# An expert stage in three banks, its weights loaded three pieces at a time

## The edit

- Gate and up are cut into three thirds of 256 columns each, side by side: one product of 512 columns fills one bank with a third of gate and the same third of up.
- Silu, the product with up, the turn of h and the split of h are done by thirds, between the products.
- The last product, down, is begun after the turn of the next block's rows, with one third of h at a time.
- A piece has 1024 columns (512 KB), an expert 18 of them. One load brings three pieces (1.5 MB) into one of two slots; a slot is loaded anew when its third piece has been split. A partition's part of a load is 12 KB in one run.
- The first two loads are issued in `route`, before the expert stage.
- The table of silu is loaded ahead of the stage.

```diff
-FC, FH = F // P, F // 2
+FC = F // P
+THIRDS = 3
+FT = F // THIRDS
-PIECE = 768
+PIECE = 1024
 PIECES = WCOLS // PIECE
-MP = PIECES // 3
+TPC = DC * 2 * FT // PIECE
+GUP = THIRDS * TPC
 RAW = 6
-XFIRST = 5
-AHEAD = 6
+PER = 3
+SLOTS = RAW // PER
@@ route, block.sync
+            for g in range(SLOTS):
+                sp.dma_start(m.slot[g], weights[0, g]).then_inc(w.raw_in[g], 16)
@@ experts
+        turned_at = [m.ps[:, bank, 0:2 * P] for bank in (3, 0, 3)]
...
             with sp.Fori(1, E) as e:
-                for q in range(PIECES):
-                    sp.wait_ge(lo_done, e * PIECES + (q - RAW + 1))
-                    sp.dma_start(m.raw[q % RAW], weights[bass.ds(e, 1), q].rearrange("o p n -> (o p) n")
-                                 ).then_inc(raw_in[q % RAW], 16)
+                for g in range(PIECES // PER):
+                    sp.wait_ge(lo_done, e * PIECES + (g - SLOTS + 1) * PER)
+                    sp.dma_start(m.slot[g % SLOTS], weights[bass.ds(e, 1), g].rearrange("o p q n -> (o p) q n")
+                                 ).then_inc(w.raw_in[g % SLOTS], 16)
@@ block.tensor
+            def gate_up(i):
+                for c in range(DC):
+                    for a, b in PARTS:
+                        mm = nc.tensor.matmul(m.ps[:, i, :], m.xT[a][:, c, :], m.third[i][b][:, c, :],
+                                              start=(c == 0 and (a, b) == PARTS[0]),
+                                              stop=(c == DC - 1 and (a, b) == PARTS[-1]))
+                mm.then_inc(gu_done, 1)
+
+            def turn_h(k, i):
+                pe.wait_ge(h_ready, k * THIRDS + (i + 1))
+                for s in range(2):
+                    c = 2 * i + s
+                    mm = nc.tensor.transpose(turned_at[i][:, s * P:(s + 1) * P], m.ex[:, c * P:(c + 1) * P], m.ident[:])
+                mm.then_inc(h_turned, 1)
+
+            def down(k, i):
+                pe.wait_ge(hhi_ready, k * THIRDS + (i + 1))
+                for part, (a, b) in enumerate(PARTS):
+                    if part == 2:
+                        pe.wait_ge(hT_ready, k * THIRDS + (i + 1))
+                    for c in (2 * i, 2 * i + 1):
+                        for half in range(2):
+                            mm = nc.tensor.matmul(m.ps[:, 4 + half, :], m.hxT[a][:, c, :],
+                                                  m.down[b][:, c, half * 512:half * 512 + 512],
+                                                  start=(c == 0 and part == 0), stop=(c == FC - 1 and part == 2))
                 return mm
...
                     pe.wait_ge(xT_ready, k * 2 + 2)
-                    pe.wait_ge(lo_done, e * PIECES + MP)
-                    for i in range(2):
-                        product([m.ps[:, i, 0:FH]], m.xT, m.gate, range(DC), FH, at=i * FH).then_inc(gu_done, 1)
-                    pe.wait_ge(lo_done, e * PIECES + 2 * MP)
-                    for i in range(2):
-                        product([m.ps[:, 2 + i, 0:FH]], m.xT, m.up, range(DC), FH, at=i * FH).then_inc(gu_done, 1)
+                    pe.wait_ge(lo_done, e * PIECES + TPC)
+                    gate_up(0)
+                    pe.wait_ge(taken, k + 2)
+                    pe.wait_ge(lo_done, e * PIECES + 2 * TPC)
+                    gate_up(1)
+                    turn_h(k, 0)
+                    pe.wait_ge(lo_done, e * PIECES + 3 * TPC)
+                    gate_up(2)
+                    turn_h(k, 1)
                     pe.wait_ge(gathered, k * 16 + 32)
-                    turn_x(0, XFIRST)
+                    turn_x()
                     pe.wait_ge(hot_ready, k + 3)
-                    pe.wait_ge(silu_ready, k * 2 + 2)
                     make_list()
...
-                    pe.wait_ge(lo_done, e * PIECES + 3 * MP)
+                    pe.wait_ge(lo_done, e * PIECES + PIECES)
                     pe.wait_ge(y_ready, k * 2 + 2)
...
+                    down(k, 0)
+                    turn_h(k, 2)
+                    down(k, 1)
+                    down(k, 2).then_inc(down_done, 1)
@@ block.scalar (VectorE follows with low, times_up and low_h in the same places)
+            nc.scalar.preload_act_table(ACT.Silu)
+            def high(e, *pieces):
+                for q in pieces:
+                    act.wait_ge(w.raw_in[q // PER % SLOTS], e * (16 * PIECES // RAW) + 16 * (q // RAW) + 16)
+                    nc.scalar.activation(piece(m.whi, q), m.raw[q % RAW], ACT.Copy).then_inc(hi_done, 1)
+            def silu(k, i):
+                act.wait_ge(gu_done, k * THIRDS + (i + 1))
+                nc.scalar.activation(m.ex[:, i * FT:(i + 1) * FT], m.ps[:, i, 0:FT], ACT.Silu).then_inc(silu_ready, 1)
+            def keep_h(k, i):
+                act.wait_ge(h_turned, k * THIRDS + (i + 1))
+                nc.scalar.activation(m.hxT[0][:, 2 * i:2 * i + 2, :], pair(turned_at[i]),
+                                     ACT.Copy).then_inc(hhi_ready, 1)
             def block_work(k, more, e):
-                act.wait_ge(gu_done, k * 4 + 2)
+                silu(k, 0)
                 if more:
-                    for q in range(AHEAD):
-                        high(e + 1, q)
-                for half in range(2):
-                    nc.scalar.activation(m.ex[:, half * FH:(half + 1) * FH], m.ps[:, half, 0:FH],
-                                         ACT.Silu).then_inc(silu_ready, 1)
+                    high(e + 1, 0, 1, 2, 3)
+                silu(k, 1)
+                keep_h(k, 0)
                 if more:
-                    for q in range(AHEAD, MP):
-                        high(e + 1, q)
-                act.wait_ge(h_turned, k + 1)
-                nc.scalar.activation(m.hxT[0][:, 0:4, :], m.ps[:, 0, :].rearrange("p (c n) -> p c n", c=4),
-                                     ACT.Copy).then_inc(hhi_ready, 1)
+                    high(e + 1, 4, 5, 6, 7)
+                silu(k, 2)
+                keep_h(k, 1)
+                keep_x(k + 1)
+                act.wait_ge(listed, k + 3)
                 take_list()
...
                 if more:
-                    for q in range(MP, MP + AHEAD):
-                        high(e + 1, q)
-                keep_x(k + 1)
+                    high(e + 1, 8, 9)
+                keep_h(k, 2)
                 if more:
-                    for q in range(MP + AHEAD, 2 * MP):
-                        high(e + 1, q)
+                    high(e + 1, 10, 11)
...
                 if more:
-                    for q in range(2 * MP, 3 * MP):
-                        high(e + 1, q)
+                    high(e + 1, *range(GUP, PIECES))
@@ kernel: weights laid out on the host as [expert, load, partition, piece of 3, 1024]
+    gate_up = np.stack([np.asarray(L0_ffn_w_gate), np.asarray(L0_ffn_w_up)], axis=1).reshape(
+        E, 2, THIRDS, FT, TPC, DC // TPC, P).transpose(0, 2, 4, 6, 5, 1, 3).reshape(E, GUP, P, PIECE)
+    down = np.asarray(L0_ffn_w_down).reshape(E, D, FC, P).transpose(0, 2, 3, 1)
+    pieces = arr(np.concatenate([gate_up, down], axis=1).reshape(E, PIECES // PER, PER, P, PIECE).transpose(0, 1, 3, 2, 4))
```

More of the change, by code:

```diff
@@ L60 @@
 WCOLS = 3 * DC * F
-PIECE = 768
+THIRDS = 3
+FT = F // THIRDS
+PIECE = 1024
 PIECES = WCOLS // PIECE
-MP = PIECES // 3
+TPC = DC * 2 * FT // PIECE
+GUP = THIRDS * TPC
 RAW = 6
-XFIRST = 5
-AHEAD = 6
+PER = 3
+SLOTS = RAW // PER
+SCRATCH = 8192
 PADROWS = P
 EPS = 1e-5
+LATE = RAW * PIECE + 3 * D + F + T * P // 2 + D + 2 * F
 ROWS = {}
@@ L147, in placed @@
         return nc.alloc_sbuf_tensor_at(name, [P, n], F32R, offset=at)
[L149 to L152, removed]
     m.whi = placed("whi", arena_at, WCOLS)
     m.wlo = placed("wlo", arena_at + 4 * WCOLS, WCOLS)
-    m.gate, m.up, m.down = zip(matrices(m.whi), matrices(m.wlo))
+    q = TPC * PIECE
+    m.third = [[v[:, i * q:(i + 1) * q].rearrange("p (c f) -> p c f", c=DC) for v in (m.whi, m.wlo)]
+               for i in range(THIRDS)]
+    m.down = [v[:, GUP * PIECE:].rearrange("p (c d) -> p c d", c=FC) for v in (m.whi, m.wlo)]
     late_at = (nc.sbuf_base + 31) // 32 * 32
-    late = sb("late", [P, 11648])
+    late = sb("late", [P, LATE])
     lat = [ROWLEN]
@@ L189, in memory @@
     m.h = sb("h", [P, T, DB])
[L190 to L196, removed]
+    m.raw = [late[:, i * PIECE:(i + 1) * PIECE] for i in range(RAW)]
+    m.slot = [late[:, i * PER * PIECE:(i + 1) * PER * PIECE].rearrange("p (q n) -> p q n", q=PER) for i in range(SLOTS)]
+    at = RAW * PIECE
+    m.xg = late[:, at:at + D]
+    m.ex = late[:, at + D:at + D + F]
+    m.yo = late[:, at + D + F:at + 2 * D + F]
+    at += 2 * D + F
+    m.oh = late[:, at:at + T * P // 2].bitcast(BF16).rearrange("p (t s) -> p t s", t=T)
+    at += T * P // 2
+    m.xT = [placed(f"xT{i}", late_at + 4 * (at + i * D), D)[:, :].rearrange("p (c n) -> p c n", c=DC)
             for i in range(2)]
-    m.hxT = [placed(f"hxT{i}", late_at + 4 * (part + 2 * D + i * F), F)[:, :].rearrange("p (c n) -> p c n", c=FC)
```

(144 more changed lines are left out.)

## The computation

```python
N, D, E, F, TOP_K = 1250, 1024, 64, 768, 8
scores = softmax(x @ gate_w.T)
topk_w, topk_ids = top_k(scores, TOP_K)          # 10000 pairs of row and expert
topk_w = topk_w / (topk_w.sum(-1) + 1e-20)
for e in range(E):                                # rows sorted by expert
    g, u = xs[e] @ w_gate[e].T, xs[e] @ w_up[e].T # 1024 -> 768 each
    y[e] = (silu(g) * u) @ w_down[e].T            # 768 -> 1024
out = x + sum over the 8 experts of topk_w * y
```

## Baseline

| | before |
|---|---|
| time, median of 3 runs | 4667.02 us (4660.06 to 4700.41) |
| span of the profiled execution | 4695.4 us |
| busy: TensorE, VectorE, ScalarE, GpSimd | 4232.7, 2583.5, 2056.4, 773.6 us |
| weight splits, 1536 each: ScalarE, VectorE | 1223.0 us (846 ns each), 1386.7 us (953 ns each) |
| weight loads | 1536 of 384 KB, median 4.7 us from issue to landing |
| queue of these loads, over the span | 648.17 MB, 40.2% of 16 DMA engines (343 GB/s while busy) |
| queue of gather and scatter | 118.38 MB, 10.8% |
| table loads of ScalarE on the line of the weight split | 63, 80.8 us |

### One profiled run, no edit

The page is one execution under the profiler, slowest core; times in us unless marked ns, Lnnn a source line. Parts: engine busy times, 40 slices in busy tenths (PEclk is TensorE's granted clock), DMA queues, the critical chain, the costliest instruction groups (busy, mean ns, idle before and its releaser), DMA issues.

```text
span 4695.4 us, 76741 instructions
## 1 busy us (share of the span) xinstructions
PE 4232.7 (90%) x24933; PEld 3689.2 (79%) x24934; DVE 2583.5 (55%) x4186; ACT 2056.4 (44%) x3196; POOL 773.6 (16%) x1114
## 2 busy tenths in 40 slices
PE   3899988889894899999999999999999999999999
PEld 3699838855442788988888899888989888888888
DVE  3232238832566565565565554766564556666664
ACT  3222100001100565565565554666555556666663
POOL 0000000000000222222222222222222222222222
PEclk7999959999897999999999999999999999999999
DMA  2011000000221686686686665878675667778774
GB/s 70 25 37 37 12 32 0 0 14 0 98 66 55 197 267 206 197 272 215 195 264 198 209 216 169 275 229 263 209 246 168 226 197 235 261 255 271 254 261 135
DMA packets 271796, 767.37 MB, mean 163 GB/s; under 512 B 29801, under 2 KB 33249, under 8 KB 271593
## 3 DMA queue, kind: packets, MB, share of 16 engines
q1 hardware_dynamic: 239190, 648.17, 40.2%
q0 software_dynamic: 32544, 118.38, 10.8%
HBM read 699.05 MB, written 67.39 MB: 163 GB/s over the span
## 4 chain that ended last, share of the span: by engine, by line
issue 35%; DMA 19%; POOLq 8%; POOL 6%
DMA out<-late,idx 19%; POOLq L1574 4%; POOL late L1579 2%; POOL meta L1571 2%; POOL meta L1573 1%; POOLq L1578 1%; POOLq L1599 1%; POOLq L1570 1%; POOLq L1568 1%; POOL meta L1567 0%; POOLq L1592 0%; POOLq L1597 0%; POOLq L1602 0%; POOLq L1595 0%; POOLq L1603 0%
## 5 line engine op out<-in xcount | busy, mean ns | idle before, releaser
L1485 DVE TENSOR_TENSOR wlo<-late,whi 128x768 fp32r<-128x768 f32 x1536 | 1386.7, 953 | 730.9 <-ACT whi L1413 726.2
L1363 PE MATMUL ps<-whi,xT 128*128 128x384 f32 x6848 | 1760.0, 335 | 2.1 <-DVE xT L1502 2.1
L1413 ACT ACTIVATE whi<-late 128x768 fp32r<-128x768 f32 x1536 | 1223.0, 846 | 219.4 <-DMA late<-in_weights 192.0
L1363 PEld LDWEIGHTS ps<-whi,xT 128*128 128x128 f32 x6848 | 1239.8, 188 | 6.9 <-issue 2.8
L1363 PE MATMUL ps<-wlo,xT 128*128 128x384 f32 x3424 | 1146.2, 335 | 0.0
L1363 PE MATMUL ps<-whi,hxT 128*128 128x512 f32 x2568 | 845.1, 404 | 29.6 <-ACT hxT L1437 28.3
L1363 PEld LDWEIGHTS ps<-wlo,xT 128*128 128x128 f32 x3424 | 643.7, 188 | 4.0
L1363 PEld LDWEIGHTS ps<-whi,hxT 128*128 128x128 f32 x2568 | 496.5, 193 | 162.2 <-ACT hxT L1437 59.6
L1363 PE MATMUL ps<-wlo,hxT 128*128 128x512 f32 x1284 | 519.3, 404 | 0.0
L1515 DVE TENSOR_TENSOR late<-ps,late 128x384 f32<-128x384 f32 x214 | 113.3, 554 | 404.3 <-PE ps L1363 285.2
L1453 ACT ACTIVATE late<-ps,meta 128x512 f32<-128x512 f32 x214 | 135.3, 683 | 397.0 <-PE ps L1363 396.8
(11 more groups left out here) (242 smaller groups left out, 4652.2 us busy)
## 6 DMA issues: line engine op xcount, KB each, us to landing
late<-in_weights SPq DMA_DIRECT2D x1536, 384.0 KB, 4.7
arena<-in_wqkv SPq DMA_DIRECT2D x48, 256.0 KB, 2.6
arena<-in_x POOLq DMA_DIRECT2D x10, 500.0 KB, 9.1
out<-arena SPq DMA_DIRECT2D x10, 500.0 KB
xn<-arena SPq DMA_DIRECT2D x10, 500.0 KB
arena<-in_wout SPq DMA_DIRECT2D x1, 4096.0 KB, 22.2
late<-in_rows SPq DMA_DIRECT2D x1, 3125.0 KB
arena<-in_x SPq DMA_DIRECT2D x6, 500.0 KB
```

The lines of the kernel that those rows point to most:

```text
L1363: mm = nc.tensor.matmul(o, left[i][:, c, :], right[j][:, c, at + half * width:at + (half + 1) * width], start=(first and c == chunks[0] an ...
L1413: nc.scalar.activation(piece(m.whi, q), m.raw[q % RAW], ACT.Copy).then_inc(hi_done, 1)
L1485: nc.vector.tensor_tensor(piece(m.wlo, q), m.raw[q % RAW], piece(m.whi, q).bitcast(F32), ALU.subtract).then_inc(lo_done, 1)
```

## Expected

TensorE was taken to bind about 77 expert-stage blocks, and weight loading and splitting about 30. Sum: 4667 - 50 (first kind) + 15 (one-block experts) - 10 (early loads), about 4620 us, between 4540 and 4720.

## Measured

Change in run time: +5.5%.

| | before | after |
|---|---|---|
| time, median of 4 runs | 4678.12 us (4660.06 to 4700.41) | 4943.25 us (4914.89 to 4950.81) |
| ratio (the medians alone give 1.0567) | | 1.0549, 95% interval 1.0498 to 1.0600 |
| profiled execution: time, span | span 4695.4 us | 4946.09 us, 4944.0 us |

What follows compares the result with a forecast made beforehand.

Steps and rivals of the forecast that it cites:

- The first kind is TensorE's own work almost without gaps: Expert-stage blocks following another of the same expert, 27.68 us each: TensorE binds, so 77 blocks gain 0.8 us each, 62 us.
- ScalarE waits for whole groups of three pieces between two silus: Deduction in the first kind of block, for weights arriving in threes: only 50 of the 62 us gained are kept.
- The saving on products, with silu between them: First kind of block: 72 products of 512 columns save 0.6 us, silu and turning h between products perhaps 0.2 more.
- 34 to 36 us: Expected time of a one-block expert's block, 35.23 us before: no gain, perhaps 15 us lost over 30 blocks.
- three turns of a slot: Weight loads of a one-block expert: 4.6 us transfer, about 2 latency, 4.8 splitting; three turns need about 34 us.
- The strongest counter-case: Two slots stretch one-block experts to 38.5 us, 30 times 4 us lost, about 4730 us; slower by over 1% given 0.18.
- TensorE is not what binds here: Blocks of one-block experts: silu's wait of 4.2 us goes, but weight loading and splitting set the time.
- no gain: Blocks of one-block experts stay at 34 to 36 us, perhaps 15 us lost over 30 blocks.
- 27.5 us of weights: Weight queue in a one-block expert: 9.4 MB at 343 GB/s take 27.5 us, without latency.
- Loading the first weights during routing saves about 10 us: Start of the expert stage: first weight loads issued during routing take about 10 us off the total.

## Afterwards

### Why the prediction was wrong

It said 4620 us, in a range from 4540 to 4720; the kernel took 4943.25, against 4678.12 before. The main cause is the load form: weights brought three pieces at a time into two slots come too late. With the same new order of work and one piece a load into six buffers the kernel took 4501.7 us. So the load form costs 442 us, and the rest of the change gains about 194 (4502 against 4696 for the kernel before, timed beside it). An expert of one block gives 18 splits of weights to that one block. Over the 28 such blocks the DMA engines were busy 78% of the time while ScalarE and VectorE waited for weights, against 96% with single pieces. Three pieces a load put alone into the old order cost about the same, 460 us.

The blocks are told apart below as the one block of a one-block expert (28), the first (35) or the last (35) block of an expert with several, and those between (8); their times are distances between the ends of successive blocks.

- "The first kind is TensorE's own work almost without gaps", said of 77 blocks that were to gain 0.8 us each, is the step that failed worst. It was read from the kernel before, where loads were fast enough to hide. That ScalarE waits for whole groups of three pieces between two silus was seen, but put at 12 us in all (62 - 50). The 35 first blocks begin while six of the expert's 18 pieces are still to be split, in program order ahead of silu, and the load that brings the last three is issued only about when the block begins (from 1.2 us before to 0.9 us after). They went from 27.33 to 31.46 us, 145 us lost. With the turn of h moved behind all products of gate and up, and the loads unchanged, these blocks took 26.41 us: the wait stands exactly there. The 35 last blocks, counted with the same gain, gained nothing (27.70 to 27.74 us).
- The saving on products, with silu between them, was sized right: 0.8 us a block forecast, 0.90 measured (27.34 to 26.44), but only in the 8 blocks that neither take in nor wait for weights.
- "34 to 36 us" for a one-block expert was mis-sized, though the mechanism, three turns of a slot, was right: they took 38.38, 109 us lost over 28 of them where the sum had 15. The strongest counter-case named 38.5, without a working for it, and reached 4730 us, since it left the first blocks out. A turn was put at 11.4 us, from 4.6 of transfer, 2 of latency and 4.8 of splitting. In one such expert three turns measured 13.7, 11.1 and 13.4 us, 12.7 on average: 7.5 for the load, from the last split before it to the first split after it, and 5.2 for the splitting, which in one turn stood behind a silu and the evacuations of h and x.
- "TensorE is not what binds here" was right of the kernel before, but "no gain" did not follow from it. These blocks kept the DMA engines busy for 32.2 of 34.49 us: 28.1 for weights and 4.1 for gather and scatter, which the forecast's 27.5 us of weights left out. With six buffers of 512 KB they took 30.33 us, with the engines again busy almost throughout: 24.9 for weights and 4.2 for the rest. So the gain came from less time on the DMA engines: weights moved at 372 instead of 346 GB/s while busy, and 9.24 instead of 9.74 MB of them fell into the block. Which edit brought this, larger pieces and buffers or silu ahead of the splits, was not tried. Nor was a third: the 168 table loads that ScalarE made in the stage before (63 and 105 on two lines, 215.5 us) are one after, and the forecast had no term for them.
- "Loading the first weights during routing saves about 10 us" did not show: TensorE's first product of the stage started at 1538.43 us, against 1541.59 before, after a wait for the gathered rows in both kernels.
- The clock was not in the sum. An idle TensorE of 3.20 us was followed by 5.8 us at the lower of its two levels, so a wait of 3.2 us cost one first block 6.1. The Trainium skill, "TensorE: Matmul & The Clock Gate", section "HAM oscillation — how this bites in real kernels", says that waits for DMA between stretches of products drop the clock, so that the next stretch starts slow; the trace agrees, with a granted clock of 0.50 behind the wait and 1.00 before it, though here TensorE waited for h, and h for silu behind the weight splits.

What makes the load form dear was taken apart in steps. Single loads issued only when three buffers were free took 4597.18 us, so late release costs 95 us. Three pieces a load in runs of 4 KB took 4865.90 us, so 269 us go to one load in place of three; that its pieces become usable only when all have landed is the likely reason, not separated from how such a load is queued. The last 77 us belong to the runs of 12 KB; why they hurt is open. The Trainium skill, "DMA: Bandwidth & Descriptors", section "Bandwidth", advises loads of 1 MiB or more for three quarters of the peak, from single transfers issued by GpSimd. For the rate alone the trace agrees in direction: 343 GB/s while busy with 384 KB loads, 357 with 512 KB, 373 with 1 MB and 370 with 1.5 MB, though the runs per partition grew with them. For the time it does not: with several loads in flight, 512 KB loads took 4502 us and 1.5 MB loads 4943.

### What to carry to other kernels

Count a buffer's whole turn, from issue through landing of the last byte to the last use, against the time in which its share must arrive. Here the same memory cut into more, smaller pieces kept the queue full, even at a lower rate while busy. Before pricing a wait that moves earlier in an engine's order, list every block that reaches it with work from the block before still queued on the engine it waits for. When a change has two parts, run each alone: here the new order with single loads was worth 4%, and the load form on the old order cost 10%.

### What was unexpected of the hardware

- With loads, slots and order kept, runs of 12 KB per partition moved faster while busy than runs of 4 KB (370 against 363 GB/s: 648.10 MB in 35.4% of 4944.0 us and in 36.6% of 4884.0 us), yet the kernel with runs of 4 KB was faster, 4865.90 against 4943.25 us. With them the first blocks of an expert gained 1.4 us each and the last ones 0.9, while one-block experts lost 0.7. The cause is not settled.
- Cutting the same 3 MB of buffers into three slots instead of two took the time from 4943 to 4546 us (a single run); going on to six took it to 4502.
